# Row moments of the feed-forward stage kept in a table, its residual sum on VectorE, its second product in two parts instead of three

## The chip, the cores and the metric

The kernel runs on 1 core of one Trainium2 chip. The metric is the device time of one execution in microseconds (us). Before the change it was 2283.29 us, the median of 3 runs (2281.12 to 2285.06).

## What is computed

The input `x` has 10000 rows (nodes) of 768 float32; 5000 edges, sorted by destination, join them.

```python
x = x + gnn(layernorm(x), Wsrc, bsrc, Wdst, bdst, attn, ln_w, ln_b, on_w, on_b, src, dst)
x = x + ffn(layernorm(x), w1, b1, alpha_w1, alpha_a1, w2, b2, alpha_w2, alpha_a2)

# gnn: two attention layers over the edges, a layer norm after each, and one at the end
for l in range(2):
    h = layer_norm(gatv2_layer(h, ...) + h, ln_w[l], ln_b[l])
return layer_norm(h, on_w, on_b)

# ffn: 768 -> 48 -> 768, weights and activations rounded to -8..7
xq = round(clip(x0 / mean(alpha_a1), -8, 7));   wq1 = round(clip(w1 / alpha_w1, -8, 7))
x1 = (xq @ wq1.T) * alpha_w1 * mean(alpha_a1) + b1
x1 = clip(gelu(x1), -10, 10)
hq = round(clip(x1 / mean(alpha_a2), -8, 7));   wq2 = round(clip(w2 / alpha_w2, -8, 7))
return (hq @ wq2.T) * alpha_w2 * mean(alpha_a2) + b2
```

A node without an incoming edge gets nothing from the attention, so for it the layers are layer norms in a row.

## The kernel before

The program has five stages, one after the other, with a barrier of all engines between them.

1. **Preparation.** Weights are split into two float16 parts, edge lists are laid out, and the small feed-forward weights are rounded. The second weight, with its bias as row 64, is written as three bfloat16 parts `w2p`.
2. **Norm stage.** For all nodes, in 40 blocks of 256 rows (`G` = 2 rows on each of 128 partitions), the chain of layer norms is computed as if no node had an edge. Results go to `h_table` (after layer 0's norm) and to `x_table` (`x` plus the last norm). `stat_table` gets mean and reciprocal deviation of `x`.
3. **Edge layers 0 and 1** (`edge_layer`), each 40 tiles of 127 edges. Rows are gathered by indirect DMA on GpSimd's queue, two large products per tile run on TensorE, and the rows of the destination nodes are overwritten in `h_table` (layer 0) or `x_table` (layer 1, `final`).
4. **Feed-forward stage**, again 40 blocks of 256 rows, read from `x_table`.

Each stage is a software pipeline. `pipeline(eng, body, first, steps, lead, tail, unroll)` writes, for each engine, the same `body(i)` over and over. Inside, `i.of(-k)` is the block that entered the pipeline k bodies earlier. The order of the `if` blocks in a body is the order of the instructions on that engine, and engines meet only through semaphores, as each executes its own instructions strictly in order. `LEAD` and `TAIL` say how many bodies run before and after; a larger `TAIL` makes the drain longer.

In a body i of the norm stage, VectorE handles the last norm of block i-6 (L614, L619, the latter with `pX` from PSUM, which TensorE filled with `x` and the last bias), the second norm of block i-4 (L628, L632) and the first of block i-2 (L645, L649). ScalarE sums `X` (L690) and, in L704, squares the rows of three levels with an accumulated sum. Small operations on `total`, `minus`, `square`, `var`, `root`, `rstd` turn these sums into means and reciprocal deviations.

In layer 1 VectorE closes a body with the two norms of a tile (L1320 to L1336) and `minus` (L1347). ScalarE squares in L1161 and L1164, ahead of the copies of `pZ` into `HS` (L1171), for which TensorE's second product (L1081, L1085) waits. GpSimd issues all gathers and the store to `x_table` (L1056).

In a body i of the feed-forward stage:

- VectorE: statistics of block i (`bn_stats` L886, `bn_aggr` L890, variance L893), clip and round of block i-1 (L897, L900), then four operations on the 48x256 hidden tile of block i-3 (L905, L907, L910, L913).
- GpSimd: adds `fOC` and `fX` for block i-5 (L788), then makes the scale `f_r` and the shift `f_nm` of block i (L792 to L798).
- TensorE: 12 transposes `fpT` of block i-2 (L814), 6 products `fpH` of block i-3 (L822), 12 products `fpO` of block i-4 (L832), in this order.
- ScalarE: normalises block i-1 into `fY` (L849), copies `fpT` to `fXT` (L857), gelu `fHG` of block i-3 (L864), copies `fpO` to `fOC` for block i-4 (L871).
- SP's queue: loads `fX` two bodies ahead (L763), stores it five bodies later (L767).

There is one `fpO` (four PSUM banks) and one `fpH`, so a product into them waits until the one before has been read:

```python
if (b := i.of(-4)).inside(NB):
    q = b.slot(2)
    eng.wait_ge(s_hq, b.n + 1)
    wait(eng, s_oc, b.n)
```

## Time and profile before

| | |
|---|---|
| median of 3 runs | 2283.29 us (2281.12 to 2285.06) |
| the profiled execution | 2283.68 us, of which the span from first to last instruction is 2282.0 us |
| mean granted TensorE clock | 0.869 of full speed |
| busy: TensorE, VectorE, ScalarE, GpSimd | 80%, 86%, 56%, 32% of the span |
| DMA | 277.08 MB, mean 121 GB/s |

The profile is of one execution. In its lines PE is TensorE's matmuls, PEld its weight loads, DVE is VectorE, ACT ScalarE, POOL GpSimd and SP the engine that issues most DMAs. L886 is line 886 of the kernel. "PEclk" is the granted TensorE clock as a share of full speed: 0.50 is 1.2 GHz and 1.00 is 2.4 GHz. A time in a row is one execution's, and durations of matmuls are modelled in their ends, so the distance from start to start says more of them.

### The profile page before, as it was taken

How to read it: one execution, taken by the hardware profiler on the slowest of the kernel's cores; microseconds unless marked ns; L12 is line 12 of the kernel's file. 1: busy time of each engine (PE TensorE's matmuls, PEld its weight loads, DVE VectorE, ACT ScalarE, POOL GpSimd, SP SyncE). 2: the span in 40 equal slices, each digit the busy share in tenths (PEclk: the TensorE clock that was granted, in tenths of full speed). 3: DMA queues.
4: the chain of work that ended last, by engine and by line, in shares of the span. 5: the costliest groups of instructions: out<-in, count | busy, mean ns of one | idle time of the engine just before them, and what ended most of it. 6: DMA issues, size and time to landing. Idle time of an engine off the chain costs nothing. (4 is left out here: it accounts for less than half of the span.)

```text
span 2282.0 us, 32789 instructions
## 1 busy us (share of the span) xinstructions
PE 1817.0 (80%) x9219; PEld 955.8 (42%) x9219; DVE 1961.5 (86%) x3969; ACT 1274.3 (56%) x2962; POOL 740.7 (32%) x872
## 2 busy tenths in 40 slices
PE   0166665666699999999994699999999996089987
PEld 0021121122355555555552355555555553044443
DVE  7599999999379988989997279999999999589996
ACT  3666666664145555555554155555555555277775
POOL 0000000000434443443421223343333332278886
PEclk9999997555699999999997799999999998555565
DMA  5656556542322222222210322323233331346662
GB/s 182 208 186 205 182 193 193 192 169 112 110 61 61 73 74 69 80 72 76 84 50 33 117 68 75 96 92 95 93 98 91 103 97 46 147 158 235 233 232 115
DMA packets 82556, 277.08 MB, mean 121 GB/s; under 512 B 24039, under 2 KB 35216, under 8 KB 82402
## 3 DMA queue, kind: packets, MB, share of 16 engines
q1 hardware_dynamic: 53986, 165.60, 21.3%
q0 software_dynamic: 24960, 100.26, 13.9%
q10 hardware_dynamic: 3456, 9.44, 1.2%
q8 instruction: 63, 1.03, 0.2%
q14 instruction: 91, 0.75, 0.1%
HBM read 161.18 MB, written 123.78 MB: 125 GB/s over the span
## 5 line engine op out<-in xcount | busy, mean ns | idle before, releaser
L1085 PE MATMUL L_pZ<-W,L_hT 128*128 128x384 f16 x5760 | 998.1, 328 | 1.6 <-issue 1.6
L1085 PEld LDWEIGHTS L_pZ<-W,L_hT 128*128 128x128 f16 x5760 | 539.3, 98 | 393.7 <-issue 64.9
L595 PE MATMUL pX<-X,ident 128*128 128x384 f32 x320 | 259.4, 914 | 0.0
L593 PE MATMUL pX<-bias,onesz 3*128 3x384 bf16 x160 | 78.0, 487 | 224.2 <-DVE Y L619 191.6
L1027 POOL MEMSET L_GA<- 1x768 f32 x2 | 1.5, 727 | 591.3 <-POOLq L121 591.3
L1222 DVE SCALAR_TENSOR_TENSOR L_hT<-L_pT,L_hT 128x768 f16<-128x768 f32 x160 | 150.5, 940 | 40.0 <-ACT L_hT L1147 40.0
L593 PEld LDWEIGHTS pX<-bias,onesz 3*128 3x128 bf16 x160 | 15.7, 98 | 395.1 <-issue 247.9
L1147 ACT ACTIVATE L_hT<-L_pT 128x768 f16<-128x768 f32 x160 | 129.5, 809 | 75.9 <-PE L_pT L1100 71.2
L1191 ACT ACTIVATE L_GA<-L_pA,L_rs 128x96 f32<-128x96 f32 x720 | 167.9, 348 | 0.6
L1171 ACT ACTIVATE L_HS<-L_pZ 128x384 f32<-128x384 f32 x160 | 74.3, 482 | 156.0 <-PE L_pZ L1085 153.3
L1156 ACT ACTIVATE L_VHI<-L_HS 128x776 f16<-128x776 f32 x80 | 68.0, 850 | 150.0 <-DVE L_HS L1244 150.0
L704 ACT ACTIVATE junk_sq<-Y,minus 128x768 bf16<-128x768 f32 x160 | 147.0, 919 | 6.8 <-DVE minus L660 6.8
L1056 POOL DMA_INDIRECT x_table<-L_U,L_idx_o x40 | 51.9, 1299 | 296.6 <-DVE L_U L1336 284.5
L832 PE MATMUL fpO<-w2p,fHQ 65*128 65x384 bf16 x480 | 142.4, 477 | 6.6 <-DVEq L915 5.6
L704 ACT ACTIVATE junk_sq<-X,minus 128x768 bf16<-128x768 f32 x80 | 74.1, 927 | 129.9 <-DVE minus L660 129.9
L1056 POOL DMA_INDIRECT h_table<-L_U,L_idx_o x40 | 47.3, 1182 | 299.5 <-DVE L_U L1324 299.5
L788 POOL TENSOR_TENSOR fX<-fOC,fX 128x1536 f32<-128x1536 f32 x40 | 137.4, 3435 | 17.6 <-ACT fOC L871 16.7
L814 PE MATMUL fpT<-identb,fXQ 128*128 128x128 bf16 x480 | 52.8, 291 | 83.3 <-DVE fXQ L900 83.2
L1208 ACT ACTIVATE L_ZC<-L_pZ 128x384 f32<-128x384 f32 x80 | 39.3, 491 | 135.8 <-PE L_pZ L1085 135.8
L1100 PE MATMUL L_pT<-ident,L_XS 128*128 128x128 f32 x480 | 66.9, 277 | 54.9 <-DMA L_XS<-h_table,L_idx_s 35.6
L1081 PE MATMUL L_pZ<-bias,ones 3*128 3x384 bf16 x320 | 105.6, 330 | 3.4 <-issue 3.4
L595 PEld LDWEIGHTS pX<-X,ident 128*128 128x128 f32 x320 | 78.9, 306 | 51.9 <-issue 51.9
(200 smaller groups left out, 3785.5 us busy)
## 6 DMA issues: line engine op xcount, KB each, us to landing
X<-in_x_dram SPq DMA_DIRECT2D x39, 768.0 KB, 6.2
h_table<-Y SPq DMA_DIRECT2D x39, 768.0 KB, 3.5
x_table<-Y SPq DMA_DIRECT2D x39, 768.0 KB, 4.4
fX<-x_table SPq DMA_DIRECT2D x39, 768.0 KB, 4.2
out_dram<-fX SPq DMA_DIRECT2D x39, 768.0 KB, 3.3
L_KR<-tile_rows SPq DMA_DIRECT2D x80, 64.0 KB, 3.0
stage<-in_L_gnn_Wsrc_dram ACTq DMA_DIRECT2D x12, 384.0 KB, 4.1
stage<-in_L_gnn_Wdst_dram ACTq DMA_DIRECT2D x12, 384.0 KB, 3.7
```

Of the source, the lines that this page charges most:

```text
L593: eng.matmul(pX[:, g, h, 0:HALF], onesz[:, :], bias[:, 2 * L, h * HALF:(h + 1) * HALF], start=True, stop=False)
L595: op = eng.matmul(pX[:, g, h, 0:HALF], ident[:, :], X[c][:, g, h * HALF:(h + 1) * HALF], start=False, stop=True)
L704: op = eng.activation(junk_sq[:, 2 * level + g, :], rows_in[b.slot(8)][:, g, :], ACT.Square, bias=minus[:, q, level, g:g + 1], accum_out=s ...
L788: eng.tensor_tensor(xb[:, :, :], OC[b.slot(2)][:, :, :], xb[:, :, :], ALU.add).then_inc(s_fin, 1)
L832: op = eng.matmul(pO[:, g, h, 0:HALF], HQ[q][:, g * P:(g + 1) * P], w2p[:, part, h * HALF:(h + 1) * HALF], start=part == 0, stop=part == 2)
L1056: eng.indirect_dma_start(table, bass.IndirectOffsetOnAxis(ap=idx_o[:, c:c + 1], axis=0), U[c][:, :], None, bounds_check=N - 1, oob_is_err= ...
L1081: eng.matmul(pZ[:, h, 0:HALF], ones3[:, :], bias[:, side, h * HALF:(h + 1) * HALF], start=start, stop=False, skip_group_check=True)
L1085: op = eng.matmul(pZ[:, h, 0:HALF], hT[side][part][:, c * P:(c + 1) * P], W[side][wpart][:, c, h * HALF:(h + 1) * HALF], start=False, stop ...
L1147: eng.activation(halves(hT[side][0][:, :]), pT[:, :, 0:HALF], ACT.Copy, scale=H_SCALE).then_inc(s_hi[side], 1)
L1171: eng.activation(HS[t.slot(4)][:, h * HALF:(h + 1) * HALF], pZ[:, h, 0:HALF], ACT.Copy, scale=Z_SCALE).then_inc(s_hscopy, 1)
L1191: op = eng.activation(GA[q][:, a:z], pA[:, bank, a - bank * VH:z - bank * VH], ACT.Copy, scale=rs[:, q, h:h + 1])
L1222: eng.scalar_tensor_tensor(halves(hT[side][1][:, :]), pT[:, :, 0:HALF], H_SCALE, halves(hT[side][0][:, :]), ALU.mult, ALU.subtract).then_i ...
```

## The change

- The mean and the reciprocal deviation that the feed-forward stage needs are made where its rows are made. The norm stage accumulates the row sum in L619, ScalarE squares a fourth level, and a new `ffn_stat` (shift and scale, already divided by the quantisation step) is stored to a new `ffn_table` seven bodies later. Layer 1 does the same for the rows it overwrites: the last addition becomes an accumulating `scalar_tensor_tensor`, there is a third square, two scalings (`so`) and one more indirect store per tile. `TAIL` of the norm stage goes from 6 to 7. Layer 0 drops an accumulation that nobody reads.
- The feed-forward stage reads `ffn_table` with a second small load per block. `bn_stats`, `bn_aggr`, the variance and all of GpSimd's work leave it; ScalarE normalises block i, not i-1.
- The residual sum is made by VectorE from PSUM, in two operations at the head of its body. ScalarE's copies to `fOC` are gone.
- Two of the three parts of the second weight, and the three rows of its bias, are stacked along the contraction in `w2a` (115 rows), and the third is `w2b` (48 rows): 8 products for 12. For this the hidden tile is made twice, in partitions 0 to 47 and 64 to 111, by a first weight with doubled columns.
- The hidden tile takes three VectorE operations for four.
- On TensorE the product `fpO` of block i-4 now stands ahead of `fpH` of block i-3.
- Bias rows of all layers lie in 15 partitions, picked by a 0/1 matrix `pick`, in place of three partitions and a matrix of ones.

```diff
 norm stage
-                                pX[:, g, :, 0:HALF], ALU.mult, ALU.add)
+                                pX[:, g, :, 0:HALF], ALU.mult, ALU.add, accum_out=total[:, q, 3, g:g + 1])
...
+                    if (b := i.of(-6)).inside(NB):
+                        eng.wait_ge(s_x1, b.n + 1)
+                    if (b := i.of(-8)).inside(NB):
+                        eng.wait_ge(s_ffn, b.n + 1)
                     eng.tensor_scalar(minus[:, q, :, :], total[:, q, :, :], -1.0 / D, None, ALU.mult).then_inc(s_minus, 1)
...
-                    for level, b in ((0, i), (1, i.of(-2)), (2, i.of(-4))):
+                    for level, b in ((0, i), (1, i.of(-2)), (2, i.of(-4)), (3, i.of(-6))):
...
+                    if (b := i.of(-7)).inside(NB):
+                        eng.wait_ge(s_new, n + 5)
+                        wait(eng, s_fout[b.slot(2)], b.turn(2) * 16)
+                        op = eng.activation(ffn_stat[:, b.slot(2), :, 1], rstd[:, q, 4 * G:5 * G], ACT.Copy,
+                                            scale=step1[:, 1:2])
+                        op.then_inc(s_fr, 1)
+                        eng.wait_ge(s_fr, b.n + 1)
+                        for g in range(G):
+                            op = eng.activation(ffn_stat[:, b.slot(2), g, 0:1], minus[:, 1 - q, 3, g:g + 1], ACT.Copy,
+                                                scale=ffn_stat[:, b.slot(2), g, 1:2])
+                        op.then_inc(s_ffn, 1)
 norm stage, SP's queue
+                    if (b := i.of(-7)).inside(NB):
+                        n = parts(b)
+                        eng.wait_ge(s_ffn, b.n + 1)
+                        eng.dma_start(ffn_table[...], ffn_stat[...]).then_inc(s_fout[b.slot(2)], 16)
 edge layer 1
+                if final and (t := i.of(-6)).inside(ET):
+                    op = eng.activation(junk_sq[:, 2, :], U[t.slot(4)][:, :], ACT.Square, bias=minus[:, p, 2:3],
+                                        accum_out=square[:, p, 2:3])
                 op.then_inc(s_sq, 1)
+            if final and (t := i.of(-7)).inside(ET):
+                c = t.slot(4)
+                eng.wait_ge(s_new, t.n + 3)
+                wait(eng, s_soput[c], t.turn(4) * 16)
+                eng.activation(so[:, c, 1:2], rstd[:, p, 2:3], ACT.Copy, scale=inv_step).then_inc(s_sr, 1)
+                eng.wait_ge(s_sr, t.n + 1)
+                eng.activation(so[:, c, 0:1], minus[:, q, 2:3], ACT.Copy, scale=so[:, c, 1:2]).then_inc(s_so, 1)
...
-                eng.tensor_tensor(u[:, :], u[:, :], ob_v[:, :], ALU.add).then_inc(s_x1, 1)
+                eng.scalar_tensor_tensor(u[:, :], u[:, :], 1.0, ob_v[:, :], ALU.mult, ALU.add,
+                                         accum_out=total[:, q, 2:3]).then_inc(s_x1, 1)
...
+                if final and (b := i.of(-5)).inside(ET):
+                    eng.wait_ge(s_x1, b.n + 1)
+                if final and (b := i.of(-7)).inside(ET):
+                    eng.wait_ge(s_so, b.n + 1)
                 eng.tensor_scalar(minus[:, q, :], total[:, q, :], -1.0 / D, None, ALU.mult).then_inc(s_minus, 1)
 feed-forward stage, TensorE
+                    if (b := i.of(-4)).inside(NB):
+                        q = b.slot(2)
+                        eng.wait_ge(s_hq, b.n + 1)
+                        wait(eng, s_fin, b.n)
+                        for g in range(G):
+                            for h in range(2):
+                                eng.matmul(pO[:, g, h, 0:HALF], HQ[q][0:FF + 3, g * P:(g + 1) * P],
+                                           w2a[:, h * HALF:(h + 1) * HALF], start=True, stop=False)
+                                op = eng.matmul(pO[:, g, h, 0:HALF], HQ[q][0:F, g * P:(g + 1) * P],
+                                                w2b[:, h * HALF:(h + 1) * HALF], start=False, stop=True)
+                        op.then_inc(s_o, 1)
                     if (b := i.of(-3)).inside(NB):
                         q = b.slot(2)
                         eng.wait_ge(s_xt, b.n + 1)
...
-                    if (b := i.of(-4)).inside(NB):
-                        q = b.slot(2)
-                        eng.wait_ge(s_hq, b.n + 1)
-                        wait(eng, s_oc, b.n)
...
 feed-forward stage, ScalarE
-                    if (b := i.of(-1)).inside(NB):
-                        q = b.slot(2)
-                        eng.wait_ge(s_nm, b.n + 1)
+                    if (b := i).inside(NB):
+                        c, q = b.slot(8), b.slot(2)
+                        eng.wait_ge(s_x[c], b.turn(8) * 32 + 32)
...
 feed-forward stage, VectorE
+                    if (b := i.of(-5)).inside(NB):
+                        xb = X[b.slot(8)]
+                        eng.wait_ge(s_o, b.n + 1)
+                        for g in range(G):
+                            op = eng.tensor_tensor(xb[:, g, :].rearrange("p (h d) -> p h d", h=2), pO[:, g, :, 0:HALF],
+                                                   xb[:, g, :].rearrange("p (h d) -> p h d", h=2), ALU.add)
+                        op.then_inc(s_fin, 1)
                     if (b := i.of(-1)).inside(NB):
...
                     if (b := i.of(-3)).inside(NB):
                         q = b.slot(2)
                         eng.wait_ge(s_gelu, b.n + 1)
+                        eng.tensor_scalar(HG[q][:, :], HG[q][:, :], 10.0, step2[0:FF, 1:2], ALU.min,
+                                          ALU.mult).then_inc(s_h1, 1)
+                        eng.wait_ge(s_h1, b.n + 1)
+                        eng.tensor_scalar(HG[q][:, :], HG[q][:, :], QN, QP, ALU.max, ALU.min).then_inc(s_h2, 1)
+                        eng.wait_ge(s_h2, b.n + 1)
                         wait(eng, s_o, b.n - 1)
+                        eng.tensor_scalar(HQ[q][0:FF, :], HG[q][:, :], ROUND, -ROUND, ALU.add,
+                                          ALU.add).then_inc(s_hq, 1)
```

In the preparation, GpSimd makes `pick` with two `affine_select`, ScalarE copies the first weight twice, SP loads `alpha_w1` and `b1` a second time (to partitions 64 to 111) ahead of the edge lists, and after the 15 placements of bias rows it places the six pieces of `w2a` and `w2b` from `w2p`.

## Rows read from the trace of the kernel before

**Rows 1.** Windows, three stages: stretch, us, busy PE, PEld, DVE, ACT, POOL, PEclk, DMA.
```profile
60.65:586.64 525.99, 318.12 (x480) 94.59 (x480) 484.75 (x920) 317.04 (x812) 0.00 (x1) 0.81 0.53 179
...
1260.56:1980.79 720.23, 632.04 (x3760) 362.03 (x3760) 620.99 (x1248) 375.15 (x962) 244.49 (x327) 0.94 0.28 88
1980.79:2282.00 301.21, 244.58 (x1200) 134.33 (x1200) 252.94 (x520) 211.69 (x281) 237.22 (x205) 0.58 0.54 205
```

**Rows 2.** Timeline, TensorE: the first and the last `fpO` (start, duration).
```profile
2006.30 2.35 PE L832 MATMUL fpO<-w2p,fHQ 65*128 65x384 bf16 x12
...
2270.29 4.02 PE L832 MATMUL fpO<-w2p,fHQ 65*128 65x384 bf16 x12 [5.63 <-DVEq L915]
```

**Rows 3.** Groups of instructions, feed-forward stage, 2060 to 2180: busy us, mean ns.
```profile
L893 DVE TENSOR_SCALAR f_var<-f_mv 128x2 f32<-128x2 f32 x18 | 19.1, 1063 | 0.6
...
L897 DVE TENSOR_SCALAR fY<-fY 128x1536 f32<-128x1536 f32 x18 | 17.0, 947 | 0.0
...
L864 ACT ACTIVATE fHG<-fpH,b1c,aw 48x256 f32<-48x256 f32 x18 | 10.0, 554 | 0.0
```

**Rows 4.** Timeline, VectorE: hidden-tile operations of one body.
```profile
2105.13 0.34 DVE L907 TENSOR_SCALAR fHG<-fHG,step 48x256 f32<-48x256 f32 x1
...
2105.51 0.28 DVE L910 TENSOR_SCALAR fHG<-fHG 48x256 f32<-48x256 f32 x1
...
2105.83 0.28 DVE L913 TENSOR_SCALAR fHQ<-fHG 48x256 bf16<-48x256 f32 x1
```

**Rows 5.** Timeline, TensorE: three groups at 1.2 GHz, two at 2.4 GHz.
```profile
2104.96 1.46 PE L814 MATMUL fpT<-identb,fXQ 128*128 128x128 bf16 x12 [0.36 <-DVE fXQ L900]
...
2106.35 1.48 PE L822 MATMUL fpH<-fXT,w1T 128*48 128x256 bf16 x6
...
2107.76 4.02 PE L832 MATMUL fpO<-w2p,fHQ 65*128 65x384 bf16 x12
...
2187.61 0.84 PE L822 MATMUL fpH<-fXT,w1T 128*48 128x256 bf16 x6
2188.38 1.80 PE L832 MATMUL fpO<-w2p,fHQ 65*128 65x384 bf16 x10
```

**Rows 6.** Timeline, norm stage: one body, and VectorE's first instruction after the last sum.
```profile
305.79 1.01 DVE L649 SCALAR_TENSOR_TENSOR Y<-Y,rstd,norm_b 128x768 f32<-128x768 f32 x1
...
306.85 0.17 DVE L660 TENSOR_SCALAR minus<-total 128x6 f32<-128x6 f32 x1
...
307.05 0.93 ACT L704 ACTIVATE junk_sq<-X,minus 128x768 bf16<-128x768 f32 x1 [3.48 <-DVE minus L660]
...
309.48 1.93 DVE L619 SCALAR_TENSOR_TENSOR Y<-Y,rstd,pX 128x768 f32<-128x768 f32 x2
...
583.15 0.16 DVE L638 TENSOR_SCALAR var<-square 128x2 f32<-128x2 f32 x1
```

**Rows 7.** Busy time in short windows around a rise of the clock, columns as in rows 1.
```profile
2066.00:2068.00 2.00, 2.00 (x9) 0.95 (x8) 1.85 (x6) 2.00 (x3) 2.00 (x1) 0.50 0.03 10
2068.90:2069.90 1.00, 0.85 (x6) 0.29 (x3) 1.00 (x2) 0.91 (x3) 0.77 (x2) 1.00 0.97 406
2070.00:2071.00 1.00, 0.00 (x0) 0.00 (x0) 0.96 (x2) 1.00 (x2) 1.00 (x1) 1.00 1.03 430
...
2072.00:2073.00 1.00, 1.00 (x7) 0.65 (x6) 0.74 (x3) 0.46 (x1) 0.80 (x3) 0.50 0.43 178
```

**Rows 8.** Timeline, edge layer 1: parts of one body.
```profile
1702.04 0.84 ACT L1171 ACTIVATE L_HS<-L_pZ 128x384 f32<-128x384 f32 x2
...
1704.02 0.33 PE L1081 MATMUL L_pZ<-bias,ones 3*128 3x384 bf16 x1
...
1713.31 0.96 DVE L1336 TENSOR_TENSOR L_U<-L_U,L_ob_v 128x768 f32<-128x768 f32 x1
1714.18 0.16 DVE L1347 TENSOR_SCALAR L_minus<-L_total 128x2 f32<-128x2 f32 x1
```

**Rows 9.** Timeline, GpSimd: the last store of edge layer 1.
```profile
1969.96 1.00 POOL L1056 DMA_INDIRECT x_table<-L_U,L_idx_o  x1 [4.67 <-issue]
```

More of the change, by code:

```diff
@@ L517, in gat_and_quantised_ffn @@
             norm_b = [sb(f"norm_b{j}", [P, D]) for j in range(2)]
-            total = sb("total", [P, 2, 3, G])
-            minus = sb("minus", [P, 2, 3, G])
-            square = sb("square", [P, 2, 3, G])
-            var = sb("var", [P, 2, 4 * G])
-            vlog = sb("vlog", [P, 2, 4 * G])
-            root = sb("root", [P, 2, 4 * G])
-            tmp = sb("tmp", [P, 2, 4 * G])
-            rstd = sb("rstd", [P, 2, 4 * G])
-            stat = sb("stat", [P, 2, G, 2])
+            total = sb("total", [P, 2, 4, G])
+            minus = sb("minus", [P, 2, 4, G])
+            square = sb("square", [P, 2, 4, G])
+            var = sb("var", [P, 2, 5 * G])
+            vlog = sb("vlog", [P, 2, 5 * G])
+            root = sb("root", [P, 2, 5 * G])
+            tmp = sb("tmp", [P, 2, 5 * G])
+            rstd = sb("rstd", [P, 2, 5 * G])
+            stat, ffn_stat = sb("stat", [P, 2, G, 2]), sb("ffn_stat", [P, 2, G, 2])
             junk_sum = ps("junk_sum", [P, 2, 2, 512])
-            junk_sq = sb("junk_sq", [P, 6, D], BF16)
+            junk_sq = sb("junk_sq", [P, 8, D], BF16)
             pX = ps("pX", [P, G, 2, 512])
@@ L732, in gat_and_quantised_ffn @@
             X = [sb(f"fX{j}", [P, G, D]) for j in range(8)]
+            FS = [sb(f"fS{j}", [P, G, 2]) for j in range(8)]
             Y = [sb(f"fY{j}", [P, G, D]) for j in range(2)]
@@ L932, in edge_layer @@
     NXS = 4 if first else 2
+    NL = 3 if final else 1
+    ffn_table, inv_step = s["ffn_table"], s["inv_step"]
     def name(x):
@@ L964, in edge_layer @@
     rs = sb(name("rs"), [P, 2, H])
-    total = sb(name("total"), [P, 2, 2])
-    minus = sb(name("minus"), [P, 2, 2])
-    square = sb(name("square"), [P, 2, 2])
-    var = sb(name("var"), [P, 2, 2])
-    vlog = sb(name("vlog"), [P, 2, 2])
-    root = sb(name("root"), [P, 2, 2])
-    tmp = sb(name("tmp"), [P, 2, 2])
-    rstd = sb(name("rstd"), [P, 2, 2])
+    total = sb(name("total"), [P, 2, NL])
+    minus = sb(name("minus"), [P, 2, NL])
+    square = sb(name("square"), [P, 2, NL])
+    var = sb(name("var"), [P, 2, NL])
+    vlog = sb(name("vlog"), [P, 2, NL])
+    root = sb(name("root"), [P, 2, NL])
+    tmp = sb(name("tmp"), [P, 2, NL])
+    rstd = sb(name("rstd"), [P, 2, NL])
     pZ = ps(name("pZ"), [P, 2, 512])
@@ L990, in edge_layer @@
                          "y", "o0", "o1", "x1"))
-    s_minus, s_sq, s_var, s_ln, s_root, s_t, s_new = (one(n) for n in (
-        "minus", "sq", "var", "ln", "root", "t", "new"))
+    s_minus, s_sq, s_var, s_ln, s_root, s_t, s_new, s_sr, s_so = (one(n) for n in (
+        "minus", "sq", "var", "ln", "root", "t", "new", "sr", "so"))
+    s_soput = [one(f"soput{j}") for j in range(4)]
     block = scope.enter_context(nc.Block())
@@ L1074, in _ @@
             eng.wait_ge(s_put[j], 16 * len(range(j, ET, 4)))
+            if final:
+                eng.wait_ge(s_soput[j], 16 * len(range(j, ET, 4)))
     @block.tensor
@@ L1080, in product @@
         def product(side, h, start):
-            eng.matmul(pZ[:, h, 0:HALF], ones3[:, :], bias[:, side, h * HALF:(h + 1) * HALF], start=start,
+            eng.matmul(pZ[:, h, 0:HALF], pick[:, 2 * layer + side, :], bias[:, h * HALF:(h + 1) * HALF], start=start,
                        stop=False, skip_group_check=True)
```

200 lines of the change are left out of this document (83 added, 117 removed).

## The prediction

> **What bounds the kernel now.** I read the page first (busy shares, the 40 slices, the chain that ended last), then the windows by stage, then the groups of instructions and the timeline of one body in each stage that the change touches. The stages stand in [rows 1], from the first instruction of each: residual and layer norms ("norm stage") 60.65 to 586.64, edge layer 0 586.64 to 1260.56, edge layer 1 1260.56 to 1980.79, feed-forward 1980.79 to 2282.00, with 60.65 us of preparation ahead of them. The reader should see that VectorE is busy 92% of the norm stage and 86% of layer 1, fill and drain included, and that the feed-forward stage keeps TensorE, VectorE and GpSimd all busy 79 to 84% of its 301 us, at a mean granted clock of only 0.58.
>
> A body of the feed-forward stage lasts 6.77 us: the product `fpO` of block 0 starts at 2006.30, that of block 39 at 2270.29 [rows 2], 39 bodies apart. On VectorE it holds four `bn_stats`, a variance step that takes 1.06 us for 2 elements a partition, the clip of 0.95 us and a rounding like it, and four operations on the 48x256 hidden tile [rows 3, 4]. TensorE is nearly as full: at 1.2 GHz the 12 products of `fpO` take 4.02 us, 0.32 us apart, the 6 of `fpH` 1.48 and the 12 transposes 1.46 us [rows 5].
>
> **The change, part by part: feed-forward stage.** Leaves VectorE: `bn_stats` (4), `bn_aggr` (2), the variance step, one of four hidden-tile operations. Leaves ScalarE: the two copies `fOC` (1.5 us). Leaves GpSimd: everything. Leaves TensorE: 4 of the 12 products of `fpO`; the more rows and columns of the new operands add nothing, as a product streams the same columns. Comes to VectorE: two `tensor_tensor` of 128x768 from PSUM, priced by the PSUM-reading L619, two in 1.93 us [rows 6]; I take 1.85 for the operation without a scalar (bounds 1.75 and 1.93, which are 39 x 0.18 = 7 us of the total). As sums of engines that looks like a large gain: VectorE 1.85 + 1.95 + 0.95 = 4.75 us, ScalarE 1.95 + 1.5 + 0.55 = 4.0, TensorE at 1.2 GHz 8 x 0.32 + 1.3 + 1.3 = 5.2.
>
> But the waits now form a ring that passes once through every body. In body i, `fpO` of block i-4 needs (`s_fin`) the residual sum of block i-5, since there is one `fpO`. `fpH` of block i-3 stands behind `fpO` in TensorE's order, where it stood ahead of it. The gelu waits for `fpH`, the hidden-tile operations for the gelu, and on VectorE the residual sum of block i-4 (body i+1) stands behind these. Before, only ScalarE's copy closed `fpO`'s round and `fpH` ran ahead of it. The ring, with TensorE at 1.2 GHz: hidden tile 0.38 + 0.32 + 0.23 = 0.93 (starts of L907, L910, L913 [rows 4] and the last one's issue), residual sum 1.85, semaphore 0.1 (an estimate), `fpO` 8 x 0.32 + 0.1 = 2.66 and `fpH` 1.48 [rows 5], gelu 0.55 [rows 3] + two semaphores 0.07. Sum 7.64 us. Clip and rounding (1.95) lie beside the products, transposes and `fXT` copies beside the gelu, hidden tile and sum. At 2.4 GHz `fpO` is 8 x 0.164 + 0.1 and `fpH` 0.84 (10 products in 1.80, 6 in 0.84 [rows 5]): sum 5.75 us. These are the ends: 7.64 is slower than 6.77, 5.75 faster, and the even point is near the middle. VectorE's 4.75 lies below both. So do the transfers: the DMA share of 0.54 [rows 1] at 6.77 us a body becomes 0.64 at 5.75.
>
> So TensorE's clock decides. In [rows 7] it was 0.50 while TensorE was busy all of 2066 to 2068, 1.00 in 2068.9 to 2071 although it did nothing from 2070 to 2071, and 0.50 again at 2072: a rise comes late in a dense stretch, and an idle gap undoes it. In the new body `fpO`, `fpH` and the next block's transposes follow each other without a wait (about 5.3 us), then TensorE waits about 2.2 us for the residual sum. I expect a rise near the end of most dense stretches, that carries over the gap into the start of the next `fpO` and is lost during it. From the end of `fpH` to the next `fpO` is 3.5 us; the rise in [rows 7] lasted about 3 us. I take 0.8 us of the ring at the full clock, which does 1.6 us of work: 7.64 - 0.8 = 6.85 us (rounded up).
> Here a rule of the Trainium skill speaks against this: "TensorE: Matmul & The Clock Gate", section "Part 4: PE-mode transpose", says that transposes do not count as TensorE activity for its clock as products do. By that rule the new dense stretch is only `fpO` and `fpH`, the clock stays low as in most of the stage now, and the ring is near 7.6 us; the rise of [rows 7] came in a stretch of products, so the trace does not exclude the rule.
>
> Fill and drain of the stage. Now 25.5 us pass from its start to `fpO` of block 0 [rows 1, 2]. New: no statistics, no GpSimd: load 4.6, normalise 1.95, clip and round 1.95, transposes 1.5, copy 1.5, and three more ScalarE turns of about 1.9 that it gives the next blocks before gelu (0.55), hidden tile (0.95): about 17.1, -8.4 us. After the last `fpO` there are 11.7 us now [rows 2]: product, ScalarE's copies, GpSimd's sum, store. New: 2.75 + 1.85 + 2.7 = 7.3, -4.4 us. Steady part: 39 x (6.85 - 6.77) = +3.1. The stage: **-9.7 us** (ends: 39 x 0.87 = +33.9 gives +21; 39 x -1.02 = -39.8 gives -53).
>
> **The norm stage** gains two squares (0.92 each) and three small ScalarE operations a body, 2.5 us, and the accumulation on L619. ScalarE now idles 3.48 us a body ahead of its squares [rows 6], so that is covered; uncovered, 2.5 x 40 = 100 us. The read of an accumulator overlaps the operation behind it, so I take 0.01 us each: 2 x 0.01 x 40 = +0.8. On SP's queue the new store of `ffn_stat` waits for the end of ScalarE's body and holds the next `X` load some 7.5 us, which then still lands a body early (loads run two bodies ahead of a 12.1 us body). Drain: what ended with the last store of `x_table` (583.15, then the next stage at 586.64 [rows 1, 6]) now goes on with two squares, the root chain, the scaling and a 2 KB store: 583.2 + 1.9 + 1.3 + 1.2 + 3 = 590.6, **+4**.
>
> **Edge layer 1** is VectorE's: between L1336 (1713.31) and the `minus` step (1714.18) pass 0.87 us, no wait [rows 8]. Now L1336 accumulates, and `minus` waits (`s_x1`) for the accumulator read: in the norm stage 1.06 us pass from such an operation (305.79) to its `minus` (306.85) [rows 6]. +0.15 a tile (bounds 0.1 and 0.2) x 38 = **+5.7**. Behind `minus` all of VectorE waits. ScalarE's third square and two scalings (1.3 us) move the `HS` copy from 1702.04 to 1703.3; it ends at 1703.8, and the product that waits for it starts at 1704.02: hidden by 0.2 us [rows 8]. The extra indirect store costs GpSimd 1.0 to 1.3 us where it is idle two thirds of the time [rows 1]. Drain: a third square (0.92) in each of three bodies on the chain squares, `var`, root, `U`, and after the last x_table store (1969.96 [rows 9]) a round of root and scaling about 2 us later: **+4.5**.
>
> Layer 0 loses an accumulation under a full TensorE: nothing. Its bias product reads 15 rows for 3: nothing. **Preparation**: two more small loads (0.4 us of SP each) ahead of the edge lists, for which VectorE waits: **+0.9**; the six placements at the end are covered by VectorE's splitting of the weights, which ends the stage.
>
> Sum: -9.7 + 0.9 + 0.8 + 4 + 5.7 + 4.5 = **+6.2 us** on the profiled execution's 2283.68 (span 2282.00 and 1.7 around it): 2289.9. The median shown is 0.4 lower: **2289.5 us**.
>
> **Rivals.** (a) The clock stays at 1.2 GHz almost throughout, as 0.58 on average now, with a ring of 7.3 to 7.64: +17.6 to +30.8 more, 2307 to 2320. For it: TensorE was busy 81% of the stage and yet got 0.58; against it: the new operands and order are denser. (b) It ends faster: the clock holds its full level over the gap, since shorter products shorten the dense part and the gap stays 2.2 us; ring 5.75 to 6.3, 2247 to 2268. It decides below a ring of 6.69 (-0.16 x 39 = -6.2), that is with 0.95 us or more of each ring at the full clock. Against it: the rise of [rows 7] was lost again, and the stage's mean is 0.58. (c) The change does what it says and no ring binds, because the sum starts before the hidden-tile operations in fact: VectorE's own 4.75 with its waits, 5.2 us: 39 x -1.65 = -64, 2225. Program order speaks against it. (d) The 0.2 us of cover in layer 1 is not there and the 1.3 us of ScalarE work goes onto the path: +49, 2339.
>
> **How the numbers follow.** Forecast (ring 6.6 to 7.1, 2280 to 2299) 0.43; (a) 0.20; (b) 0.18; a ring of 6.3 to 6.6 between (b) and the forecast 0.07; (c) 0.06; (d) 0.06. A difference of 0.2% (4.6 us) is about what a measurement tells from none. Of the forecast's 0.43, 0.15 lies within it and the rest above: faster 0.30, same 0.15, slower 0.55. The range 2256 to 2320 leaves out (c), (d) and the lower part of (b); the forecast's own is 2280 to 2299.
>
> **What would show it.** In the feed-forward stage VectorE idle ahead of the hidden-tile operations, waiting for the gelu, more than 1.5 us a body; TensorE idle ahead of `fpO`, waiting for the residual sum, about 2 us a body; a body of 6.6 to 7.1 us and a mean clock of 0.6 to 0.75; a first `fpO` about 17 us into the stage. In layer 1 `minus` about 1.0 us after the start of the operation that L1336 becomes. The prediction is wrong if VectorE never waits for the gelu, if the clock is 0.9 or more, or if a norm body has grown beyond 12.2 us.

## The result and the profile after

The changed kernel takes **2353.11 us** (median of 4 runs, 2347.86 to 2357.59) against 2284.18 for the kernel before beside it: ratio 1.0302, 95% interval 1.0275 to 1.0329. It is 3.0% slower. The prediction said slower as the likeliest sign, but 2289.5 us, and its range ended at 2320: it was wrong by 64 us. The profiled execution has a span of 2353.5 us, 71.5 more than before.

The windows by stage of the changed kernel (norm stage, layer 0, layer 1, feed-forward stage; columns as in [rows 1], which they answer):

```profile
60.63:595.12 534.49, 315.27 (x480) 93.91 (x480) 487.11 (x1006) 414.27 (x1094) 0.00 (x0) 0.61 0.53 177
595.12:1267.44 672.32, 621.29 (x3760) 363.63 (x3760) 557.38 (x1163) 349.00 (x880) 262.18 (x327) 0.96 0.24 70
1267.44:2005.47 738.03, 632.89 (x3760) 361.60 (x3760) 626.99 (x1293) 431.26 (x1124) 301.80 (x367) 0.94 0.29 86
2005.47:2353.50 348.03, 239.54 (x1040) 130.64 (x1040) 180.40 (x280) 153.53 (x201) 0.56 (x2) 0.57 0.48 177
```

| term, us | predicted | measured | from |
|---|---|---|---|
| preparation | +0.9 | 0.0 | start of the norm stage 60.63 against 60.65 |
| norm stage | +4.8 | +8.5 | 534.5 against 526.0 |
| layer 0 | 0 | -1.6 | 672.3 against 673.9 |
| layer 1 | +10.2 | +17.8 | 738.0 against 720.2 |
| feed-forward, fill | -8.4 | -7.3 | first `fpO` 18.2 into the stage, 25.5 before |
| feed-forward, drain | -4.4 | -3.7 | 8.0 from the last `fpO` to the end, 11.7 before |
| feed-forward, 39 bodies | +3.1 | +57.9 | 8.25 us a body against 6.77 |
| sum | +6.2 | +71.5 | |

The reader should see in the last window that VectorE is busy 180 of 348 us, where it was 253 of 301, and TensorE 240, about as before, with a third fewer products of `fpO`. The work went away and the stage grew: no engine is the bound. The groups of instructions on the page say who waits for whom (number, busy us, mean ns, idle time of the engine before them, and what ended it):

```profile
L836 PE MATMUL fpO<-w2a,fHQ 115*128 115x384 bf16 x160 | 74.1, 463 | 91.4 <-DVE fX L891 91.4
L906 DVE TENSOR_SCALAR fHG<-fHG,step 112x256 f32<-112x256 f32 x40 | 14.1, 353 | 148.2 <-ACT fHG L877 148.2
L877 ACT ACTIVATE fHG<-fpH,b1c,aw 112x256 f32<-112x256 f32 x40 | 22.6, 565 | 177.3 <-PE fpH L846 177.3
```

TensorE waits for VectorE's residual sum, VectorE for the gelu, ScalarE for `fpH`: the ring of the prediction. One turn of it, from the timeline of the changed kernel with TensorE at 1.2 GHz:

```profile
2186.55 1.82 DVE L891 TENSOR_TENSOR fX<-fpO,fX 128x768 f32<-128x768 f32 x2 [0.19 <-issue]
...
2188.43 0.50 PE L836 MATMUL fpO<-w2a,fHQ 115*128 115x384 bf16 x1 [2.43 <-DVE fX L891]
...
2188.86 0.50 PE L838 MATMUL fpO<-w2b,fHQ 48*128 48x384 bf16 x1
2189.29 0.50 PE L836 MATMUL fpO<-w2a,fHQ 115*128 115x384 bf16 x1
...
2191.89 1.53 PE L846 MATMUL fpH<-fXT,w1T 128*112 128x256 bf16 x6
...
2193.53 0.56 ACT L877 ACTIVATE fHG<-fpH,b1c,aw 112x256 f32<-112x256 f32 x1 [4.97 <-PE fpH L846]
...
2194.13 0.35 DVE L906 TENSOR_SCALAR fHG<-fHG,step 112x256 f32<-112x256 f32 x1 [3.81 <-ACT fHG L877]
...
2195.05 1.82 DVE L891 TENSOR_TENSOR fX<-fpO,fX 128x768 f32<-128x768 f32 x2
```

The steps between these starts are 1.88 (residual sum and semaphore; predicted 1.95), 3.46 (`fpO`; predicted 2.66), 1.64 (`fpH`; 1.48 and a semaphore), 0.60 (gelu; 0.55 and a semaphore) and 0.92 (hidden tile; 0.93): 8.50 us, 0.86 more than predicted. `fpO` alone is off by 0.80; `fpH` is off by 0.12, the others by less than 0.1. The eight products of `fpO` come 0.43 us apart, where those of 65 rows came 0.32 apart [rows 5]. The weight loads of the same stretch stand beside it:

```profile
2188.42 0.11 PEld L836 LDWEIGHTS fpO<-w2a,fHQ 115*128 115x128 bf16 x1 [2.70 <-DVE fX L891]
2188.85 0.10 PEld L838 LDWEIGHTS fpO<-w2b,fHQ 48*128 48x128 bf16 x1 [0.33 <-issue]
2189.28 0.10 PEld L836 LDWEIGHTS fpO<-w2a,fHQ 115*128 115x128 bf16 x1 [0.33 <-issue]
```

Each load begins only 0.01 us ahead of its own product, and 0.42 us after the product before it began. Between equal products a load begins together with the product before it (the padded kernel below).

The kernel before had products of unequal row counts too, in edge layer 1. Directly behind the bias product L1081 of [rows 8], which is over 3 rows and starts at 1704.02 us, its timeline has 18 products over 128 rows (L1085, the same 384 columns), from 1704.28 us and 3.10 us long. From the bias product to the first of them pass 0.26 us at the full clock. The 18 equal ones come 0.163 us apart (3.10 less the last one's 0.33, in 17 steps). It is the same wherever these two follow each other at the full clock (317 times, middle value 0.264). So 0.1 us a turn stood in the trace before the change. The second product of this pair has another type as well (float16), so this pair alone does not say that the row count is the cause; the experiments below do.

In layer 1, VectorE's steps that answer to [rows 8] (the last sum of a tile, its accumulator read, `minus`, and the next body's first copy):

```profile
1727.30 0.96 DVE L1359 SCALAR_TENSOR_TENSOR L_U<-L_U,L_ob_v 128x768 f32<-128x768 f32 x1
1728.18 0.08 DVE L1359 DVE_READ_ACCUMULATOR L_U<-L_U,L_ob_v 128x1 f32 x1
1728.46 0.17 DVE L1375 TENSOR_SCALAR L_minus<-L_total 128x3 f32<-128x3 f32 x1 [0.20 <-DVE L_U L1359]
1728.57 0.17 DVE L1260 COPY L_HS<-L_pS 128x8 f32<-128x8 f32 x1
```

From the start of the sum 1.16 us pass to `minus` where it was 0.87, and 1.27 to the copy where it was 0.94 (L1237 in the kernel before, 1713.31 to 1714.25): 0.33 us more a tile. At the end of the norm stage, SyncE's queue, and behind it the last stores of `x_table` in the kernel before:

```profile
587.36 0.30 SPq L582 DMA_DIRECT2D x_table<-Y  x1
590.53 2.14 SPq L597 DMA_DIRECT2D ffn_table<-ffn_stat  x2
595.12 0.34 SPq L1008 DMA_DIRECT2D L_attn_v<-in_L_gnn_attn_dram  x1
```

```profile
555.46 28.10 SPq L561 DMA_DIRECT2D x_table<-Y  x4
```

From the last `x_table` store to the next stage pass 7.8 us; before it was 3.4 (the last of the four starts at 583.26, 0.30 us before their end, and the next stage at 586.64 [rows 1]). The last sums themselves start at 585.37, 4.1 us later than before (581.30): 0.03 us a body over 36 bodies, and the last three bodies, which are short of other work, 10.2 us each instead of 8.8, 8.8 and 10.2. In these VectorE waits for `pX`, whose products ran at a granted clock of 0.50 there (before: 0.82 from 560 to 570). The kernel before with only a later stage edited (below) also had 0.50 there, and its last three bodies took 10.2 us each with none of the new work in them: these 2.8 us belong to the granted clock.

### The profile page after: what moved, and what is told of

It is laid out like the page before. It is cut to its first block and busy times, and to the rows that moved or that the text cites. A ratio compares the mean times of both kernels' runs of the same rounds, so it can differ in the third digit from the quotient of the medians.

```text
span 2353.5 us, 32591 instructions
## 1 busy us (share of the span) xinstructions
PE 1812.0 (77%) x9059; PEld 951.6 (40%) x9059; DVE 1894.5 (80%) x3820; ACT 1370.3 (58%) x3327; POOL 569.5 (24%) x715
## 5 line engine op out<-in xcount | busy, mean ns | idle before, releaser
L621 PE MATMUL pX<-bias,pick 15*128 15x384 bf16 x160 | 77.5, 484 | 231.2 <-DVE Y L647 198.5
L736 ACT ACTIVATE junk_sq<-Y,minus 128x768 bf16<-128x768 f32 x240 | 220.5, 920 | 6.9 <-DVE minus L692 6.9
L621 PEld LDWEIGHTS pX<-bias,pick 15*128 15x128 bf16 x160 | 15.7, 98 | 400.3 <-issue 252.0
L836 PE MATMUL fpO<-w2a,fHQ 115*128 115x384 bf16 x160 | 74.1, 463 | 91.4 <-DVE fX L891 91.4
L906 DVE TENSOR_SCALAR fHG<-fHG,step 112x256 f32<-112x256 f32 x40 | 14.1, 353 | 148.2 <-ACT fHG L877 148.2
L877 ACT ACTIVATE fHG<-fpH,b1c,aw 112x256 f32<-112x256 f32 x40 | 22.6, 565 | 177.3 <-PE fpH L846 177.3
L1060 POOL DMA_INDIRECT x_table<-L_U,L_idx_o x40 | 58.6, 1464 | 233.5 <-DVE L_U L1359 220.8
L1093 PE MATMUL L_pZ<-bias,pick 15*128 15x384 bf16 x320 | 105.6, 330 | 3.1 <-issue 3.0
L827 PE MATMUL fpT<-identb,fXQ 128*128 128x128 bf16 x480 | 58.5, 311 | 58.8 <-DVE fXQ L900 54.8
```

The lines of the kernel that those rows point to most:

```text
L621: eng.matmul(pX[:, g, h, 0:HALF], pick[:, 2 * L, :], bias[:, h * HALF:(h + 1) * HALF], start=True, stop=False)
L736: op = eng.activation(junk_sq[:, 2 * level + g, :], rows_in[b.slot(8)][:, g, :], ACT.Square, bias=minus[:, q, level, g:g + 1], accum_out=s ...
L836: eng.matmul(pO[:, g, h, 0:HALF], HQ[q][0:FF + 3, g * P:(g + 1) * P], w2a[:, h * HALF:(h + 1) * HALF], start=True, stop=False)
L1060: eng.indirect_dma_start(table, bass.IndirectOffsetOnAxis(ap=idx_o[:, c:c + 1], axis=0), U[c][:, :], None, bounds_check=N - 1, oob_is_err= ...
L1093: eng.matmul(pZ[:, h, 0:HALF], pick[:, 2 * layer + side, :], bias[:, h * HALF:(h + 1) * HALF], start=start, stop=False, skip_group_check=True)
```

## The experiments

**TensorE's order restored.** All else of the change stays.

```diff
 # TensorE, feed-forward stage
-  fpO of block i-4
   fpH of block i-3
+  fpO of block i-4
```

> The changed kernel with one thing undone: on TensorE the product fpH of block i-3 stands ahead of fpO of block i-4 again; operands and VectorE's order stay. Theory (the ring with fpH and gelu in it sets the body of 8.25 us): the ring falls apart, what remains is TensorE's own work at 1.2 GHz, 8 x 0.43 + 1.3 + 1.3 = 6.1 to 6.5 us a body, so the feed-forward stage loses 39 x 1.75 to 2.15 = 68 to 84 us and the time is 2269 to 2285. Rival 1 (the residual sum read from PSUM, or the transfers, which took 0.48 of the stage, are what costs): the order changes nothing, 2345 to 2360. Rival 2 (the smaller ring residual sum, fpO, residual sum binds by itself, 1.81 + 3.45 + 0.2 = 5.5 us): not visible, TensorE's sum is above it; a body under 5.7 us would speak for neither.

Measured: 2280.3 us (2276.57 to 2283.6), ratio to before 0.9981 (0.9971 to 0.9991). The feed-forward stage took 273.2 us, 74.8 less. Undoing one link of the ring took the 57.9 us of the steady part away and 17 more, so the ring was the cost. But the bodies were not all alike: the first six lasted 4.5 to 5.5 us, nearly all after them 6.3 to 8.1 (mean 6.34), so something else than TensorE's 6.1 us bound the later ones.

**The second product over 115 rows.** Its weights get zero rows, order and waits stay.

```diff
-w2a, w2b = sb("w2a", [FF + 3, D], BF16), sb("w2b", [F, D], BF16)
+w2a, w2b = sb("w2a", [FF + 3, D], BF16), sb("w2b", [FF + 3, D], BF16)   # zeroed first
...
-  op = eng.matmul(pO[:, g, h, 0:HALF], HQ[q][0:F, g * P:(g + 1) * P], w2b[...], ...)
+  op = eng.matmul(pO[:, g, h, 0:HALF], HQ[q][0:FF + 3, g * P:(g + 1) * P], w2b[...], ...)
```

> The changed kernel, order and all waits as they are, with the second product of each pair read over 115 rows as the first one is (the weights of the rows that it did not read are zero, so the sum is the same). Theory (a change of the row count between two products keeps the second's weight load from running beside the first, which makes them 0.43 us apart at 1.2 GHz): they come 0.32 us apart, the ring of 8.49 us loses 8 x 0.11 = 0.86, the time falls by 39 x 0.7 to 0.9 = 27 to 35 us, to 2318 to 2326. Rival 1 (a product over 115 rows is slower whatever stands beside it): the spacing stays 0.43 and the time 2348 to 2358. Rival 2 (writing a bank twice in turn costs, not the rows): the same, 0.43 and no change.

Measured: 2300.85 us (2298.16 to 2303.72), ratio 1.0069 (1.0052 to 1.0085): 52 us less than the changed kernel, more than any theory had. TensorE's timeline and weight loads in this kernel:

```profile
2133.51 0.32 PE L837 MATMUL fpO<-w2a,fHQ 115*128 115x384 bf16 x1 [2.24 <-DVE fX L892]
2133.51 0.10 PEld L839 LDWEIGHTS fpO<-w2b,fHQ 115*128 115x128 bf16 x1
2133.67 0.32 PE L839 MATMUL fpO<-w2b,fHQ 115*128 115x384 bf16 x1
2133.68 0.10 PEld L837 LDWEIGHTS fpO<-w2a,fHQ 115*128 115x128 bf16 x1
2133.84 0.33 PE L837 MATMUL fpO<-w2a,fHQ 115*128 115x384 bf16 x1
```

The load for L839 now starts with L837's product, 0.16 us ahead of its own. Products are 0.16 us apart at this clock, where the changed kernel with restored order shows 0.26 to 0.27. At 1.2 GHz the ring's turn is 7.52 us, at times 7.62, so 0.87 to 0.97 less; the theory had 0.86. The mean body is 6.86 us, though, 1.39 less: the rest came with TensorE's clock, which was at its higher level more often. The same kernel in short windows (columns as in [rows 7]):

```profile
2129.50:2131.00 1.50, 1.50 (x15) 1.43 (x13) 0.35 (x1) 0.97 (x2) 0.00 (x0) 0.50 0.44 82
2131.50:2133.50 2.00, 0.00 (x0) 0.02 (x1) 2.00 (x4) 2.00 (x4) 0.00 (x0) 1.00 0.67 259
2133.50:2134.50 1.00, 0.99 (x7) 0.61 (x8) 0.97 (x2) 0.32 (x1) 0.00 (x0) 1.00 0.22 86
2135.00:2137.50 2.50, 2.50 (x18) 2.22 (x17) 0.79 (x3) 1.19 (x2) 0.00 (x0) 0.50 0.50 199
```

0.50 while TensorE is busy throughout, 1.00 in the gap where it waits for the residual sum, still 1.00 for the next `fpO`, and lost in `fpH` behind it. That is the course that the prediction gave. Over the 39 bodies the granted clock is 0.69, in the changed kernel 0.57.

**The products in another order, shapes unchanged.** First the four over 115 rows, then the four over 48.

```diff
 for g in range(G):
     for h in range(2):
         eng.matmul(pO[:, g, h, 0:HALF], HQ[q][0:FF + 3, ...], w2a[...], start=True, stop=False)
+for g in range(G):
+    for h in range(2):
         op = eng.matmul(pO[:, g, h, 0:HALF], HQ[q][0:F, ...], w2b[...], start=False, stop=True)
```

> The changed kernel with the eight products of fpO in another order and of unchanged shapes: the four over 115 rows first, then the four over 48 rows, so that the row count changes once within a block and not seven times. Theory (the change of the row count costs): six of the products come 0.32 us apart and one 0.43, the body loses 6 x 0.11 = 0.65 us, the time falls by 20 to 26 us to 2327 to 2333. Rival 1 (a 115-row product costs 0.43 by itself, a 48-row one 0.32, or the other way round): half of it, 10 to 17 us, with two kinds of spacing, one in each half. Rival 2 (neither): no change, 2348 to 2358.

Measured: 2309.46 us (2306.42 to 2314.24), ratio 1.0102 (1.0082 to 1.0121); the slow bodies last 7.8 us, 0.68 less than 8.49, the mean 7.15. TensorE's groups in this kernel, where 115 rows turn into 48 and 48 into 128:

```profile
2130.21 1.44 PE L836 MATMUL fpO<-w2a,fHQ 115*128 115x384 bf16 x4 [2.24 <-DVE fX L893]
...
2131.58 1.46 PE L840 MATMUL fpO<-w2b,fHQ 48*128 48x384 bf16 x4
...
2132.96 1.11 PEld L848 LDWEIGHTS fpH<-fXT,w1T 128*112 128x112 bf16 x6 [0.62 <-issue]
```

Four products take 1.37 and 1.38 us, where four steps of 0.32 would take 1.28. From start to start the steps of the first four are 0.27, 0.32, 0.32 and 0.46 us, those of the second four 0.29, 0.32, 0.32 and 0.45: the long one stands where the row count changes, the short one right behind a pause or a change. That is about 0.1 us in all for each turn, and both kinds are alike. So neither shape is slow; the turn between them is. The padded kernel, too, turns from 115 rows to 128 at `fpH` (2134.65 to 2134.81 us, 0.16 apart, as between equal products), and that one is free. What costs is the turn between 48 rows and 115 or 128.

A sentence of the Trainium skill fits this result: "TensorEngine Tiling (Array Packing)", section "Key Properties", says that a change of the tiling mode, and not of the tile alone, drains TensorE. No run here shows that products over few rows run in another mode than those over 65 and more; if they do, the three kernels agree with the sentence: the changed kernel makes eight turns a block (seven within `fpO`, one to `fpH`) at 0.1 us each, the regrouped one two at 0.2 us together, and the padded one's turn from 115 to 128 rows costs nothing.

The number of output columns seems to act likewise. In the kernel before, `fpH` has 48 of them, and from the last transpose to its first product pass 0.24 us at 1.2 GHz, where transposes come 0.11 us apart; in the kernel with TensorE's order restored it has 112, and the same step takes 0.11. No run changes the columns alone.

**Both edits** (order and padding).

> Both edits together: fpH ahead of fpO on TensorE, and both products over 115 rows. Theory: TensorE needs 8 x 0.32 + 1.3 + 1.3 = 5.2 to 5.4 us a body at 1.2 GHz, VectorE 4.7 to 4.9 without waits; body 5.3 to 5.8, so the stage loses 39 x 2.45 to 2.95 = 96 to 115 us and the time is 2238 to 2257, below the 2284 of the kernel before. Rival (with the ring gone VectorE or the load of 8 blocks from memory binds at 6 us or more, and the padding adds nothing to the order): 2268 to 2285, as with the order alone.

Measured: 2271.52 us (2271.19 to 2277.56), ratio 0.9945 (0.9928 to 0.9962): 9 us below the order alone and 15 above the expected range; the rival, that something else binds at 6 us or more, was right. The mean body is 6.18 us: again 4.4 to 5.4 us for the first seven and 6.4 to 7.4 for nearly all after. In this kernel ScalarE's normalisation waited for loads 30 times between 2020 and 2265, 89.1 us in all and 3.6 at most; behind that line, SyncE's queue:

```profile
ACT fY L863 <- DMA fS<-ffn_table: 89.1, 30, 3.6
```

```profile
2127.21 0.36 SPq L806 DMA_DIRECT2D out_dram<-fX  x1
2132.79 0.33 SPq L800 DMA_DIRECT2D fX<-x_table  x1
2133.32 0.33 SPq L802 DMA_DIRECT2D fS<-ffn_table  x1
2133.91 0.35 SPq L806 DMA_DIRECT2D out_dram<-fX  x1
```

This is a second ring. The load of block i+2 waits until the store of the block that had its buffer has landed (5.58 us after its issue), that store was the instruction just before it in the queue, and the next store stands behind the load (1.12 us): 6.7 us. The first bodies are free of it, as their loads go to fresh buffers.

**The store ahead of the load**, on top of both edits, and the same edit alone in the kernel before:

```diff
 # SyncE, feed-forward stage
+  store of block i-5
   loads of block i+2
-  store of block i-5
```

> The kernel with both edits of TensorE's side (fpH ahead of fpO, both products over 115 rows) and one more edit in the feed-forward stage: on SyncE's queue the store of block i-5 stands ahead of the load of block i+2, not behind it. Its bodies lasted 4.5 us as long as loads went to fresh buffers, and 6.9 us after. Theory (a ring through the queue: the load waits until the store of the block that had its buffer has landed, that store was issued just before, and the next store stands behind this load): the wait goes to a store issued a whole body earlier, the body falls to 4.7 to 5.6 us, the stage by 39 x 0.6 to 1.5 = 23 to 58 us, the time to 2213 to 2248. Rival (two transfers of 0.79 MB a body at once have no more throughput than that, the share of the transfers was 0.67): the body stays 6.0 to 6.2 us, the time 2265 to 2275.

> The kernel before with that last edit alone: in the feed-forward stage the store of block i-5 ahead of the load of block i+2. Theory 1 (its body of 6.77 us was set by the same ring through SyncE's queue, which went unnoticed): the body falls by 0.3 to 1 us, the time by 12 to 40 us. Theory 2 (it was set by TensorE, VectorE and GpSimd, busy 79 to 84 per cent, as the prediction says): within 4 us of 2284.

Measured: 2213.11 us (2211.42 to 2216.97), ratio **0.9683 (0.9664 to 0.9701)**, and in the kernel before 2283.36 us (2281.75 to 2287.49), ratio 0.9995 (0.9985 to 1.0006), its feed-forward stage 300.8 us for 301.2. The queue's ring lay hidden below the 6.77 us of the kernel before and became the bound as soon as the other ring had gone. (There, too, each load waited for the store just before it, but that landed in 3.3 us.) The body is now 4.65 us, at a granted clock of 0.90 over the stage and a DMA share of 0.83 with 297 GB/s. The kernel with both edits moved 226 GB/s over its 39 bodies, so the rate of the transfers was not what held it. The window of the stage with the store first:

```profile
2004.71:2212.20 207.49, 127.91 (x1040) 86.18 (x1040) 177.99 (x280) 152.76 (x201) 0.56 (x2) 0.90 0.83 297
```

VectorE is busy 178 of 207 us, fill and drain included: its instructions stand almost without a gap in the usual body of 4.51 us, so it is the main bound now. ScalarE still waits for a load in 16 bodies, 21 us in all.

**That order of SyncE alone in the changed kernel.**

> The changed kernel with only SyncE's order edited in the feed-forward stage (store of block i-5 ahead of the load of block i+2). Theory (there the ring through TensorE, ScalarE and VectorE binds at 8.25 us, the queue's at 6.9 us lies below it): the stage stays at 346 to 350 us, the time 2349 to 2357. Rival (the queue had a part in the 8.25 us): the stage below 340 us.

Measured: one run, 2349.82 us; the stage 345.1 us, a microsecond under what was expected, the body 8.18 for 8.25, its long turns 8.49 as before. Next to nothing while the first ring stands.

**The padding undone with both rings gone.**

> The fastest kernel so far in the feed-forward stage (fpH ahead of fpO, both products over 115 rows, store ahead of the load: body 4.65 us, VectorE busy 86% of the stage) with the 115 rows of the second product undone. Theory (the spacing of the products cost only because it lay on the ring; with the ring gone TensorE needs 8 x 0.26 + 0.84 + 0.8 = 3.7 us at 2.4 GHz and 6.1 at 1.2 GHz, against VectorE's 4.5): if the clock stays at the 0.90 it had, the body is 4.6 to 5.0 and the time 2213 to 2228. Rival (with loads exposed the clock falls back as it did in the changed kernel, TensorE binds at up to 6.1 us): 2240 to 2270.

Measured: 2219.12 us (2216.89 to 2221.8), ratio 0.9715 (0.9695 to 0.9735), body 4.65 us over the 39 bodies, granted clock 0.87 in the stage. The 0.1 us a product that cost 0.87 us a body on the ring costs nothing in the body beside it; the stage is 208.7 us against 207.5, and of the 6 us between the medians the rest lies in other stages and in the spread of runs. The granted clock over the 39 bodies was 0.92 in spite of the exposed loads, so these alone do not hold it down.

**The ring by halves.** TensorE's order as changed, padding and the store first, and `s_o` and `s_fin` counted per half block.

```diff
-wait(eng, s_fin, b.n)
 for g in range(G):
+    wait(eng, s_fin, b.n * 2 - 1 + g)
     ... four products of half g ...
-op.then_inc(s_o, 1)
+    op.then_inc(s_o, 1)
...   # VectorE waits for s_o and counts s_fin by halves in the same way
```

> The changed kernel with TensorE's order as changed (fpO ahead of fpH), both products over 115 rows (body 6.86 us so far), the store ahead of the load, and the semaphores of fpO and the residual sum counted by half block: the products of the first half need only the first half of the residual sum of the block before. Theory (the ring is a sum of latencies, and half of the residual sum, 0.93 us, leaves it): body 5.8 to 6.1 us, the stage 39 x 0.8 to 1.05 = 31 to 41 us shorter than 293, the time 2260 to 2270. Rival (the body of 6.86 is bound by an engine or by transfers): 293 us of the stage stay, 2296 to 2303; or, if the queue's order was its bound, more than 41 us.

Measured: 2257.7 us (2251.47 to 2260.07), ratio 0.9871 (0.9848 to 0.9895); stage 253.5 us, body 5.88 against 6.86. The long bodies last 6.5 to 6.7 us, where the padded kernel's last 7.5 to 7.6: 0.9 to 1.0 less, about the half of the residual sum; the mean fell by 0.98 as the granted clock rose too (0.78 over the bodies for 0.69). No work was removed, and the stage is 39.5 us shorter. The store's place is not what did it: in the padded kernel ScalarE never waited for a load over the 39 bodies. The time came out 2 us under the expected 2260 to 2270.

**Layer 1 in parts**, both on the kernel of 2213.11 us. Left out: in the one the row sum of the last step and the wait for it, in the other the third square, the scalings, the indirect store and the drain body that they need.

```diff
 # first kernel
-eng.scalar_tensor_tensor(u[:, :], u[:, :], 1.0, ob_v[:, :], ALU.mult, ALU.add,
-                         accum_out=total[:, q, 2:3]).then_inc(s_x1, 1)
+eng.tensor_tensor(u[:, :], u[:, :], ob_v[:, :], ALU.add).then_inc(s_x1, 1)
...
-    eng.wait_ge(s_x1, b.n + 1)
 # second kernel
-op = eng.activation(junk_sq[:, 2, :], U[...], ACT.Square, bias=minus[:, p, 2:3], accum_out=square[:, p, 2:3])
...
-eng.activation(so[:, c, 1:2], ...)   # and the second one, and the store of so
```

> e5 with one part left out in edge layer 1: the last sum of a tile is a plain tensor_tensor again, without the row sum and without the wait of the minus step for it (so the third moment is not that of the rows; the work on it, square, scalings and store, still runs). Layer 1 lasted 738 us with the change, 720 before. Theory (the accumulator read and the wait in front of minus cost 0.3 us a tile, 38 tiles): 725 to 728 us. Rival (ScalarE's third square and the scalings are what lengthens the tiles): 736 to 739 us.

> e5 with the other part left out in edge layer 1: no third square, no scalings and no indirect store of the moments, and so one body less at its end; the row sum and its wait stay (the feed-forward stage then reads the moments that the norm stage stored). Theory (steady part by the sum's wait, the end by the third square): layer 1 keeps 0.3 us a tile more than before and loses the 8 us by which its end has grown: 729 to 733 us. Rival (the square and the GpSimd store cost in the steady part): below 725 us.

Measured, one run each: layer 1 takes 721.8 us without the sum and 729.1 without the square, 737.9 with both and 720.2 in the kernel before. The usual step from tile to tile is 16.00 us before, 16.03 without the sum, 16.24 without the square, 16.3 to 16.4 with both. The sum with its wait is worth 16.1 us, more than the 10 to 13 expected; the square 8.8, of which about 1.1 us in each of the last three bodies. The two overlap, as their sum is more than the 17.7 us between 737.9 and 720.2: with the sum in place the square adds 0.06 to 0.14 us a tile, without it 0.03.

**`minus` moved** behind the next body's large multiplication, nothing left out.

```diff
 # VectorE, layer 1, end of body i
-wait s_u, s_y, s_x1, s_so;  minus[:, q] = -total[:, q] / D
 # VectorE, layer 1, body i+1, behind the HS multiplication
+wait s_u, s_y, s_x1, s_so;  minus[:, p] = -total[:, p] / D
```

> The same kernel with an edit in edge layer 1 alone: the minus step of a tile is issued by VectorE in its next body, behind the large HS multiplication, and no longer at once behind the last sum whose accumulator it waits for. Theory (what lengthened the tiles by 0.3 to 0.4 us is that wait, directly in front of minus): tiles of 16.0 us again, layer 1 723 to 727 us instead of 738, the time 2198 to 2203. Rival (ScalarE's squares come later with it, and the chain square, var, root, U then binds): 738 or more, 2213 or more.

Measured: **2197.98 us** (2196.65 to 2200.0), ratio **0.9622 (0.9603 to 0.9640)**, the fastest here and just below the expected range; layer 1 722.4 us, tiles 15.97 to 16.05. VectorE's rows show no idle time between the sum and `minus`:

```profile
1715.19 0.96 DVE L1370 SCALAR_TENSOR_TENSOR L_U<-L_U,L_ob_v 128x768 f32<-128x768 f32 x1
1716.08 0.08 DVE L1370 DVE_READ_ACCUMULATOR L_U<-L_U,L_ob_v 128x1 f32 x1
1716.08 0.16 DVE L1261 COPY L_HS<-L_pS 128x8 f32<-128x8 f32 x1
1716.27 0.15 DVE L1264 TENSOR_TENSOR L_HS<-L_HS,L_srow 1x8 f32<-1x8 f32 x1
1716.46 0.96 DVE L1268 TENSOR_TENSOR L_HS<-L_HS 128x768 f32<-128x768 f32 x1
1717.34 0.16 DVE L1279 TENSOR_SCALAR L_minus<-L_total 128x3 f32<-128x3 f32 x1
```

## Why the prediction was wrong

- **The ring: right, and shown.** Its waits stand in the page in its order, undoing one of its links took 74.8 us off the stage, and taking half of the residual sum out of it took 0.9 to 1.0 us off the long bodies. Of the signs that the prediction named, the waits for the gelu and for the residual sum came; the body of 6.6 to 7.1 us and the clock of 0.6 to 0.75 did not (8.25 and 0.57).
- **The step that failed: `fpO` as 8 x 0.32 + 0.1 us, with the remark that "the more rows and columns of the new operands add nothing, as a product streams the same columns".** The 0.32 came from a stretch of twelve products of one shape [rows 5]. The change puts two shapes in turn. The products come 0.43 us apart, `fpO` takes 3.46 us for 2.66, the ring 8.49 for 7.64. At 39 bodies that is 33 us, 31 of them `fpO`'s. The price could have been read beforehand: 0.1 us for the turn from 3 rows to 128, right behind the product shown in [rows 8].
- **The clock: the right course, a size that hung on the failed step.** Predicted were 0.8 us given back in each body. The changed kernel got 8.49 - 8.25 = 0.24, which is the other 22 us (39 x 0.56). With the spacing repaired and nothing else touched it got 7.52 - 6.86 = 0.66 (0.76 from 7.62), and the body is 6.86 us, where the prediction said 6.85. That the two agree to 0.01 is partly luck: `fpO` was 0.14 us shorter there (2.52) than the prediction's 2.66, and the clock gave back about that much less. The 33 us of spacing and the 22 of clock make the 55 by which the steady part was missed. The rule of the Trainium skill that was weighed there ("TensorE: Matmul & The Clock Gate", "Part 4: PE-mode transpose") would have left the ring near 7.6 us in the padded kernel. It was 6.86; the rise came at the end of a stretch that holds products and transposes, so the trace neither needs nor excludes the rule. The stretch ahead of the rise in [rows 7], which the prediction calls one of products, held twelve transposes as well (L814, from 2064.27).
- **Rival (a)** had the right sign and the right reason in part (clock at 0.57), and still ended at 2320, since it used the same 2.66 us. No bound of the range contained a product with its weight load exposed: that was the missing end.
- **Fill and drain of the stage:** -11.0 us for -12.8, near. The terms that the prediction gives for the fill add up to 18.7 us, not to 17.1; 18.2 were measured.
- **Layer 1: right place, too small (10.2 us for 17.8).** `minus` came 1.16 us after the last sum starts, not about 1.0; the 0.15 us a tile were 0.3 to 0.4. The drain was right in size: +4.5 forecast, and the last three tiles and what follows them took 5.2 us more. Rival (d), the uncovered `HS` copy, is refuted: with all of ScalarE's new work in place and the sum gone, tiles are 16.03 us.
- **Norm stage: right in the drain** (7.8 us where 3.4 were; predicted +4, measured +4.4), low by 3.3 us before it, of which 2.8 are the granted clock in the last three bodies, as the kernel before shows too when it gets 0.50 there. Whether the new work makes that level likelier is open: the profiles of kernels with it have 0.50 to 0.57 there, but so has one of two without (0.50).
- **Layer 0 and preparation:** 0 and +0.9 us forecast, -1.6 and 0.0 measured.
- **What no rival named:** the ring through SyncE's queue. It did not bear on the time of the changed kernel (345 us for the stage with it repaired, 348 without), but it would have held every optimistic rival: (c), "no ring binds, 5.2 us", was out of reach, as the body was 6.2 to 6.3 us even with TensorE's order restored.

## What to carry to other kernels

When work leaves the busy engines, sum the latencies of every closed chain of waits through the body, those through a DMA queue included (store landed, load issued, next store behind it), and compare them with the busiest engine; a buffer's or an instruction's place in the order is then worth more than the work saved. Take a product's price from a stretch with the same alternation of shapes, not from one of equal shapes (a bias product beside a full one will do), and on a ring keep all products of a block at one row count, with zero rows if need be. Put the step that reads a fresh row sum behind an independent long operation of the same engine.
